# Gram products by groups of two heads, and new slots for parts of the schedule

## What was changed

The rows of the q and k weights are put in another order: head by head, 24 columns of q and then 24 of k, so that 96 columns hold q and k of two heads. The Gram matrix is then two products of 96x96, one for each group, in place of one of 96x192 and one of 96x96. The norms, the logits, the softmax, the factors of the attention matrix and some constants follow this layout. The layer norm's variance uses the tile of ones, with the division put into the scale of the logarithm. Some parts of the schedule get other slots: two of the recurrence's pairs, the four units of v, the group norm of the next image, some of its loads, and the logits and factors.

```diff
+GROUPS = 2
+GCOLS = C // GROUPS
...
-PARAMS = (("ident", C), ("gavg", C), ("center", C), ("chan_avg", C), ("head_mask", C), ("wpfT", C), ("kvrT", 3 * C),
-          ("dw2", TAPS), ("dwv", TAPS), ("tempc", 1), ("lng", 1), ("lnb", 1), ("wdec", 1), ("uc", 1))
+PARAMS = (("ident", C), ("gavg", C), ("center", C), ("head_mask", C), ("wpfT", 2 * C), ("kvrT", 3 * C),
+          ("dw2", TAPS), ("dws", TAPS), ("tempc", 2), ("lng", 1), ("lnb", 1), ("wdec", 1), ("uc", 1))
...
-UNIT_SLOT = [6, 7, 20, 21]
+UNIT_SLOT = [4, 5, 18, 19]
 TAP_SLOT = [9, 24]
 TAP_PARTS = 8
 
 
-BESIDE = {'pairs': [9, 17, 24, 31, 36, 44, 51, 60], 'max': 0, 'diff': 1, 'exp': 2, 'scan': 4, 'weigh': 5, 'sums': 6, 'den': 6, 'num': 7, 'y': 8, 'r': 8, 'sigmoid': 9, 'gate': 11, 'centre': 12, 'square': 12, 'var': 13, 'rstd': 14, 'norm': 15, 'wo': 16, 'last': 17}
+BESIDE = {'pairs': [9, 18, 24, 30, 36, 44, 51, 60], 'max': 0, 'diff': 1, 'exp': 2, 'scan': 4, 'weigh': 5, 'sums': 6, 'den': 5, 'num': 6, 'y': 8, 'r': 8, 'sigmoid': 9, 'gate': 11, 'centre': 12, 'square': 12, 'var': 13, 'rstd': 14, 'norm': 15, 'wo': 16, 'last': 17}
...
-ATT = {'norms': 34, 'logits': 35, 'softmax': 36, 'factors': 36, 'taps': 37, 'matrices': 38, 'largest': 39, 'split': 40}
+ATT = {'norms': 34, 'logits': 36, 'softmax': 36, 'factors': 37, 'taps': 37, 'matrices': 38, 'largest': 39, 'split': 40}
 GN2 = dict(stats=0, mean=1, spread=2, var=3, scale=4, bias=5, copied=6, r=20)
-GN1 = {'stats': 20, 'mean': 23, 'spread': 24, 'var': 25, 'scale': 26}
+GN1 = {'stats': 21, 'mean': 24, 'spread': 25, 'var': 26, 'scale': 27}
 STREAM = 2
-STATS_SLOT = [3, 4, 12, 16]
-LOAD_SLOT = [0, 1, 5, 8, 14, 18, 48, 51]
+STATS_SLOT = [3, 4, 12, 17]
+LOAD_SLOT = [0, 1, 5, 8, 15, 19, 48, 51]
 KEEP_SLOT = 22
-SPLIT_SLOT = [45, 48, 51, 54]
+SPLIT_SLOT = [45, 48, 51, 55]
...
-        logits, bd, m1 = sb("logits", [C, C]), sb("bd", [C, C]), sb("m1", [C, C])
-        expd, rk_diag, rk_row = logits, bd, m1
+        logits, m1 = sb("logits", [C, C]), sb("m1", [C, C])
+        rk_row, attn = m1, sb("attn", [C, GROUPS * C])
+        squares, diag = xn_m2[:, 0:QK], xn_m2[:, TAPS * C:(TAPS + 1) * C]
...
+        def keys_of(t):
+
+            return t.rearrange("p (h s e) -> p h s e", h=HEADS // GROUPS, s=2)[:, :, 1, :]
+
+        def by_head(t):
+            return t.rearrange("p (h e) -> p h e", e=D)
+
+        def group(t, g, n):
+            return t[:, g * n:(g + 1) * n]
+
+        def attn_of(g):
+
+            return attn[:, g * (C + GCOLS):g * (C + GCOLS) + GCOLS]
...
                 m = min(128, NPOS - 128 * i)
                 pe.wait_ge(qk_evac, NQ * b + i + 1)
                 r = qkT[0:m, i % QRING, :]
-                pe.matmul(GRAM[0:C, 0:QK], r[:, 0:C], r[:, 0:QK], start=(i == 0), stop=False)
-                pe.matmul(GRAM[0:C, QK:QK + C], r[:, C:QK], r[:, C:QK], start=False, stop=(i == NQ - 1)).then_inc(gram, 1)
+                for g in range(GROUPS):
+                    mm = pe.matmul(group(GRAM[0:C, :], g, C), group(r, g, C), group(r, g, C), start=(i == 0 and g == 0),
+                                   stop=(i == NQ - 1 and g == GROUPS - 1))
+                mm.then_inc(gram, 1)
...
                     pe.wait_ge(dk_ready, b + 1)
-                    pe.matmul(SMALL[0:C, 0:C], ones[0:C, 0:C], rk_diag[:], start=True, stop=True).then_inc(rk_ps, 1)
+                    pe.matmul(SMALL[0:C, 0:C], ones[0:C, 0:C], diag, start=True, stop=True).then_inc(rk_ps, 1)
                 if slot == ATT["factors"]:
                     pe.wait_ge(bd_ready, b + 1)
-                    pe.matmul(SMALL[0:C, 0:C], wkpT[:], bd[:], start=True, stop=True)
-                    pe.matmul(SMALL[0:C, C:QK], bd[:], wpfT, start=True, stop=True).then_inc(m_ps, 1)
+                    for g in range(GROUPS):
+                        pe.matmul(SMALL[0:C, g * GCOLS:(g + 1) * GCOLS], group(wkpT, g, C), attn_of(g), start=True, stop=True)
+                    for g in range(GROUPS):
+                        mm = pe.matmul(SMALL[0:C, C:QK], group(attn, g, C), group(wpfT, g, C), start=(g == 0),
+                                       stop=(g == GROUPS - 1))
+                    mm.then_inc(m_ps, 1)
...
-                        pe.matmul(bank[4 + d][0:C, :], chan_avg, sq[:, d * CHUNK:(d + 1) * CHUNK],
+                        pe.matmul(bank[4 + d][0:C, :], ones[0:C, 0:C], sq[:, d * CHUNK:(d + 1) * CHUNK],
...
                     act.wait_ge(lg_max, b + 1)
-                    act.activation(expd[:], logits[:], ACT.Exp, bias=att[:, 6:7], accum_out=att[:, 7:8]).then_inc(ex_ready, 1)
+                    for g in range(GROUPS):
+                        ex = group(logits, g, GCOLS)
+                        e = act.activation(ex, ex, ACT.Exp, bias=att[:, 6 + g:7 + g], accum_out=att[:, 2 + g:3 + g])
+                    e.then_inc(ex_ready, 1)
...
-                        act.activation(sq[:], PROJ, ACT.Ln, bias=ln_eps).then_inc(ln_var, 1)
+                        act.activation(sq[:], PROJ, ACT.Ln, bias=ln_eps, scale=1.0 / C).then_inc(ln_var, 1)
...
 
                     dve.wait_ge(gram, NQ * (b + 1))
-                    for n, tile in enumerate((bd, m1)):
-                        o = n * QK
-                        dve.tensor_tensor(tile[:], GRAM[0:C, o:o + C], ident, ALU.mult).then_inc(squared, 1)
-                    for n, tile in enumerate((bd, m1)):
-                        dve.wait_ge(squared, 2 * b + n + 1)
-                        dve.tensor_reduce(att[:, n:n + 1], tile[:], AX, ALU.add).then_inc(nn_ps, 1)
-                    dve.wait_ge(nn_ps, 2 * b + 2)
+                    for u in range(2):
+                        dve.wait_ge(taps_done[u], (TAPS - 1) * (UNITS // 2) * (b + 1))
+                    sq3, gram3 = (t.rearrange("p (g c) -> p g c", g=GROUPS) for t in (squares, GRAM[0:C, 0:QK]))
+                    dve.tensor_tensor(sq3, gram3, ident.unsqueeze(1).to_broadcast([C, GROUPS, C]), ALU.mult).then_inc(squared, 1)
+                    dve.wait_ge(squared, b + 1)
+                    dve.tensor_reduce(att[:, 0:2], sq3, AX, ALU.add).then_inc(nn_ps, 1)
+                    dve.wait_ge(nn_ps, b + 1)
                     dve.tensor_scalar(att[:, 0:2], att[:, 0:2], eps2, None, ALU.max).then_inc(nn_cl, 1)
                     dve.wait_ge(rn_ready, b + 1)
-                    dve.tensor_scalar(att[:, 8:9], att[:, 2:3], tempc, None, ALU.mult)
-                    dve.tensor_scalar(rk_diag[:], ident, att[:, 3:4], None, ALU.mult).then_inc(dk_ready, 1)
+                    for g in range(GROUPS):
+                        dk_g = dve.tensor_scalar(by_head(group(diag, g, GCOLS)), keys_of(ident), att[:, 2 + g:3 + g], None, ALU.mult)
+                    dk_g.then_inc(dk_ready, 1)
+                    dve.tensor_tensor(att[:, 8:10], att[:, 2:4], tempc, ALU.mult).then_inc(rs_ready, 1)
                 if slot == ATT["logits"]:
 
                     dve.wait_ge(rk_ps, b + 1)
                     dve.tensor_copy(rk_row[:], SMALL[0:C, 0:C]).then_inc(rk_sb, 1)
                     dve.wait_ge(rk_sb, b + 1)
-                    dve.scalar_tensor_tensor(out=logits[:], in0=GRAM[0:C, C:QK], scalar=att[:, 8:9], in1=rk_row[:],
-                                             op0=ALU.mult, op1=ALU.mult).then_inc(lg_step, 1)
+                    dve.wait_ge(rs_ready, 2 * b + 1)
+                    for g in range(GROUPS):
+                        lg = dve.scalar_tensor_tensor(out=by_head(group(logits, g, GCOLS)), in0=keys_of(group(GRAM[0:C, :], g, C)),
+                                                      scalar=att[:, 8 + g:9 + g], in1=by_head(group(rk_row, g, GCOLS)),
+                                                      op0=ALU.mult, op1=ALU.mult)
+                    lg.then_inc(lg_step, 1)
                     dve.wait_ge(lg_step, 3 * b + 1)
                     dve.tensor_tensor(logits[:], logits[:], head_mask, ALU.add).then_inc(lg_step, 1)
                     dve.wait_ge(lg_step, 3 * b + 2)
-                    dve.tensor_reduce(att[:, 13:14], logits[:], AX, ALU.max).then_inc(lg_step, 1)
+                    dve.tensor_reduce(att[:, 0:2], logits[:].rearrange("p (g c) -> p g c", g=GROUPS), AX, ALU.max).then_inc(lg_step, 1)
                     dve.wait_ge(lg_step, 3 * b + 3)
-                    dve.tensor_scalar(att[:, 6:7], att[:, 13:14], -1.0, None, ALU.mult).then_inc(lg_max, 1)
+                    dve.tensor_scalar(att[:, 6:8], att[:, 0:2], -1.0, None, ALU.mult).then_inc(lg_max, 1)
                 if slot == ATT["softmax"]:
                     dve.wait_ge(ex_ready, b + 1)
-                    dve.reciprocal(att[:, 14:15], att[:, 7:8]).then_inc(rs_ready, 1)
-                    dve.wait_ge(rs_ready, b + 1)
-                    dve.tensor_scalar(bd[:], expd[:], att[:, 14:15], None, ALU.mult).then_inc(bd_ready, 1)
+                    dve.reciprocal(att[:, 0:2], att[:, 2:4]).then_inc(rs_ready, 1)
+                    dve.wait_ge(rs_ready, 2 * b + 2)
+                    for g in range(GROUPS):
```

(66 more changed lines are left out.)

## What the kernel has to compute

```python
def mdta_forward(x, temperature, w_qkv, w_qkv_dw, w_proj, w_kv, ..., w_kv_dw, w_projf):   # 4 heads, d = 24
    qkv = dwconv3x3(conv1x1(x, w_qkv), w_qkv_dw)
    q, k, v = jnp.split(qkv, 3, axis=1)
    q = l2norm(q.reshape(b, HEADS, d, hw))
    k = l2norm(k.reshape(b, HEADS, d, hw))
    attn = jax.nn.softmax(jnp.einsum('bhds,bhes->bhde', q, k) * temperature, axis=-1)
    out = conv1x1(jnp.einsum('bhde,bhes->bhds', attn, v).reshape(b, c, h, w), w_proj)
    kvf = dwconv3x3(conv1x1(out, w_kv), w_kv_dw)
    ...
    outf = conv1x1(jnp.einsum('bhde,bhes->bhds', attn, vf).reshape(b, c, h, w), w_projf)

# x is (8, 96, 64, 64) float32; _gn is a group norm of 32 groups
x = x + mdta(_gn(x))
x = x + rwkv(_gn(x))
# rwkv: k, v, r = x Wk, x Wv, x Wr; a scan forward and one backward over the 4096 pixels,
# y = (p + e^(u+k) v) / (q + e^(u+k)); h = sigmoid(r) * mean of both; layer norm; Wo
```

## Baseline

| | before |
|---|---|
| median of 3 runs | 1899.61 us (1893.59 to 1899.66) |
| profiled execution | 1893.84 us, span 1891.9 us |
| TensorE (PE) busy | 1561.0 us, 83% |
| VectorE (DVE) busy | 1502.8 us, 79% |
| ScalarE (ACT) busy | 996.3 us, 53% |
| DMA, mean | 46 GB/s |

### One profiled run, no edit

One profiled execution on the slowest core, in us unless ns is written; L12 is line 12 of the kernel. 1 busy time (PEld: TensorE's weight loads), 2 busy tenths in 40 slices (PEclk: granted clock), 3 DMA queues, 4 the chain that ended last, 5 costly groups with the idle time before them and its releaser, 6 DMA issues. The chain is left out here.

```text
span 1891.9 us, 26388 instructions
## 1 busy us (share of the span) xinstructions
PE 1561.0 (83%) x9860; PEld 1034.0 (55%) x9860; DVE 1502.8 (79%) x2073; ACT 996.3 (53%) x1205; POOL 38.5 (2%) x37
## 2 busy tenths in 40 slices
PE   0799988998988998988988898898989898886135
PEld 0795775466744775456744676456754576432011
DVE  5424488997889788887889878898789778898896
ACT  1222254665546654655547565565547565456465
POOL 5000000000000000000000000000000000000000
PEclk9999999999999999899999999899999999886557
DMA  3303210220212120220212120130212111100001
GB/s 79 87 26 84 54 51 21 60 73 10 68 40 79 42 69 21 60 66 18 68 35 65 54 64 22 52 85 17 68 30 63 29 28 41 32 17 17 0 0 33
DMA packets 41073, 86.45 MB, mean 46 GB/s; under 512 B 11856, under 2 KB 18800, under 8 KB 38640
## 3 DMA queue, kind: packets, MB, share of 16 engines
q1 hardware_dynamic: 40944, 84.73, 16.5%
HBM read 36.19 MB, written 12.58 MB: 26 GB/s over the span
## 5 line engine op out<-in xcount | busy, mean ns | idle before, releaser
L643 PE MATMUL banks<-wq_a,x_a 128*128 128x192 f16 (+1 forms) x2376 | 415.7, 247 | 52.4 <-DVE cols L1445 29.9
L643 PE MATMUL banks<-wq_b,x_b 128*128 128x192 f16 (+1 forms) x2376 | 415.2, 246 | 0.0
L886 ACT ACTIVATE qkT<-banks,pix_mask 128x192 f32<-128x192 f32 (+1 forms) x264 | 109.3, 417 | 438.0 <-PE banks L643 437.9
L643 PEld LDWEIGHTS banks<-wq_a,x_a 128*128 128x128 f16 (+1 forms) x2376 | 235.8, 99 | 86.3 <-issue 48.1
L643 PEld LDWEIGHTS banks<-wq_b,x_b 128*128 128x128 f16 (+1 forms) x2376 | 234.1, 99 | 32.9 <-issue 32.8
L1326 DVE TENSOR_TENSOR_SCAN q_run<-ax,q_run,bx 96x512 f32<-96x512 f32 x128 | 157.2, 1268 | 100.6 <-ACT ax L987 98.3
L643 PE MATMUL banks<-v_a,a_a 128*96 128x512 f16 x576 | 224.4, 390 | 0.1
L643 PE MATMUL banks<-v_b,a_b 128*96 128x512 f16 x576 | 223.0, 387 | 0.0
L635 PE MATMUL banks<-xs,kvr_scaled 96*96 96x512 f32 x256 | 128.5, 629 | 47.6 <-ACT kv L876 40.9
L1157 DVE SCALAR_TENSOR_TENSOR v_acc<-xn_m,dws,v_acc 96x378 f32<-96x378 f32 (+3 forms) x256 | 140.2, 593 | 27.4 <-ACT v_acc L914 26.9
L1362 DVE TENSOR_TENSOR_SCAN o_run<-cols,o_run,kv 96x512 f32<-96x512 f32 x128 | 157.2, 1268 | 2.3
(11 more groups left out here) (179 smaller groups left out, 2766.6 us busy)
## 6 DMA issues: line engine op xcount, KB each, us to landing
xst<-x SPq DMA_DIRECT2D x56, 384.0 KB, 3.7
xs<-x SPq DMA_DIRECT2D x15, 768.0 KB, 7.4
x_b<-x_a SPq DMA_DIRECT2D x32, 195.0 KB, 2.5
x_c<-low SPq DMA_DIRECT2D x96, 65.0 KB, 2.0
out<-xs SPq DMA_DIRECT2D x8, 768.0 KB, 4.3
out<-xs SPq DMA_DIRECT2D x14, 384.0 KB, 4.0
v_b<-v_a SPq DMA_DIRECT2D x16, 195.0 KB, 2.5
v_c<-low SPq DMA_DIRECT2D x48, 65.0 KB, 2.1
```

Of the source, the lines that this page charges most:

```text
L643: mm = pe.matmul(dst, stationary, moving, start=(i == 0), stop=(i == n - 1))
L886: act.activation(qkT[0:m, i % QRING, :], QBANK[RING_BANK["q", i]][0:m, 0:QK], ACT.Copy, scale=pix_mask[0:m, i:i + 1]).then_inc(qk_evac, 1)
```

## Measured

Run time went down by 1.5%.

| | before | after |
|---|---|---|
| median | 1896.69 us (4 runs, 1893.59 to 1899.66) | 1868.14 us (4 runs, 1866.60 to 1870.65) |
| ratio | | 0.9851, 95% interval 0.9826 to 0.9875 |
| span of the profiled execution | 1891.9 us | 1865.8 us |

The account below looks back on a forecast made before the run. TensorE was taken to set the pace in slots 0 to 33 of each step. From 1899.6 us, minus 43 for Gram products, plus 10 for lost slack, minus 6 for the softmax wait, gave about 1861 us, range 1846 to 1882.

Parts of the forecast that it names:

- the softmax's wait: Factors of the attention matrix: their 19.5 us wait for the softmax would about half vanish, 5 to 10 us, 6 summed.
- The size of the saving on the products: Gram products in q and k stage: 0.49 us per block falls to about 0.32, about 43 us over 264 blocks.
- hide their weight loads: Gram products: the 96-column product's 0.16 us step shows that it can still hide a float32 weight load.
- TensorE sets the pace: Slots 0 to 33 of each step: TensorE's products follow without a gap, hardly waiting for q and k's evacuation (9.1, 5.5 us).
- The deduction of 5 to 15 us for lost slack: Each step 5.4 us shorter: some gain turns into waits for scans and the recurrence's results; 10 us in the sum.
- The attention chain's added operations: Small operations added on VectorE and ScalarE: about 1 us per image, mostly covered by TensorE's v chunks.
- VectorE's load: VectorE is busy 184.4 us of a 220 us window, so a step shorter by 5.4 us leaves it less slack.
- The strongest way to the other side: Moved slots make VectorE late, TensorE waits and its clock falls: 6 us lost per image, 1905 us; chance of slower 0.03.

## Review

### Why the prediction was right, and where it was not

The time was forecast at 1861 us (1846 to 1882) and measured at 1868.1 us, faster by 28.5 us against a forecast of 38.6. 3 us of that difference is the base: the forecast began at 1899.6 us, the median of three runs, and four runs give 1896.7. The direction and the range held, but the reasoning had a wrong step in the middle, and the number came near because errors of both signs met. For the stages of q and k (from an image's first product of q and k to its first dense chunk of v) 33 us less were forecast and 27.6 measured; for the softmax's wait 6 us less were forecast, and the stages of v and the attention matrix became 6.3 us longer; the output convolution and the tail, which were not in the sum, became 5.3 us shorter.

- **The size of the saving on the products was right.** The forecast took 0.165 us per block off the Gram products, 43 us in all. The starts of products show 0.49 us before and 0.34 us after, 0.15 us per block and 39.6 us over 264 blocks. The shorter products hide their weight loads, as forecast: they start about 0.17 us apart. The first image, which has no recurrence beside it, gives nearly all of it: its q and k stage fell from 78.6 to 73.8 us.
- **"TensorE sets the pace" in the q and k stage was wrong, and this is the step that failed.** It said that the products there follow one another without a gap, from a stretch of 20 us in which TensorE was busy 18.66 us (so idle 1.3), and from two small waits for ScalarE's copy of q and k. It left out that TensorE waited some 12 us in each inner image for ScalarE and VectorE. Some of these results hardly come earlier when TensorE gets faster: the exponentials of one pair start 75.03 us after the start of the fourth image's stage, and 75.46 us before. With the whole new layout and all slots (the places in the schedule) as before, the kernel took 1893.95 us, ratio 1.0001: nothing was gained. Its q and k stages idle 21.9 us more and lose 14 us more to the lower clock, which uses up 36 of the 39.6 us; the other stages cancel to within 3 us. The wait for a bank that ScalarE empties shows it most plainly: 1.01 us with the long Gram product, 1.17 us with the short one, and over the whole kernel 40.9 and 45.3 us in 29 waits.
- **The slots were taken as neutral, apart from the logits and a way to lose.** They are what lets the saving out. Alone, with the old Gram products, they made the kernel 10 us faster (ratio 0.9946), and under them the new Gram products are worth another 16 us (1884.5 to 1868.1; 18 by the ratios), where they were worth nothing under the old ones. That is the main cause of the measured 28.5 us: shorter products together with a schedule in which TensorE waits less for ScalarE and VectorE (72.6 us in the q and k stages of the kernel after, 95.7 us with the same products in the old slots). With the new Gram products, moving only the four units of v gave 5 us and moving only the recurrence's list cost 4 to 5 us, both gave 11 to 13 us; the rest came with the group norm, the logits and the loads, which were not separated further.
- **The deduction of 5 to 15 us for lost slack fits the number by luck.** The q and k stages became 27.6 us shorter for 39.6 us saved, so 12 us were given back. But that is net of what the slots brought: in the old slots 36 us were given back, and the deduction was made with the slots taken as neutral. Its reason, waits for the scans and the recurrence, doesn't account for the 12 us either. Idle time stayed the same (73.8 and 72.6 us), and TensorE lost about 23 us at its lower clock in place of 5. After a wait of 3.57 us for the group variance its products stand 0.16 us apart in place of 0.08, at a granted clock of 0.50: it runs at 1.2 GHz. About half of the 23 us follows this wait, the other half lies at the start of the stages, where the first product waits up to 2.5 us in place of 1.6. In the forecast the clock stood only in the sentence on the other side. The Trainium skill, "TensorE: Matmul & The Clock Gate", section "What's actually happening", says that "the default state is throttled, and activity releases the throttle"; the trace agrees with its fall after the wait. With the new layout in the old slots this is paid a second time: the saving turns into 21.9 us of waiting, and another 14 us go to the lower clock.
- **The forecast that half of the wait at the factors vanishes was wrong.** It grew from 19.5 to 27.6 us, the wait at the matrices from 2.2 to 13.4 us, and that at the product for the largest value fell from 20.4 to 1.7 us. The stages with them became 6.3 us longer. The growth comes with the recurrence's moved list: with the new Gram products and only this list moved the wait at the factors is 44.5 us, with all slots old 21.9 us. The later logits and factors hold it down: put back into their old slots, all else as after, it is 52.2 us and the kernel 0.4% slower.
- **The attention chain's added operations were forecast at about 1 us per image, mostly covered.** With all slots old, the stage of v and the attention matrix became 0.9 us longer in the first image (25.5 to 26.4 us), uncovered, and 0.2 to 0.3 us in the second and fifth; the others grew by 1.7 to 1.9 us, with more time at the lower clock in four of them and more idle time in the last.
- **VectorE's load was named as what makes the gain smaller, and that holds only in small part.** With 81 us of its work taken out of the kernel before, the time stayed (ratio 0.9996), and with the same cut the new Gram products in the old slots brought 6.8 us in place of nothing. In the kernel before, VectorE itself idled 98.3 us for ScalarE's exponentials ahead of the scans. That the order of work on each engine counts more than its amount is what these runs leave; the chain that sets the length of the stage is not shown.
- **The strongest way to the other side did not come about, but its parts were real.** It had the moved slots make VectorE late, TensorE wait for it and its clock fall in the gaps, for 1905 us. The wait at the group variance is up to 3.6 us in each inner image, with a fallen clock after it. Moving that product a slot later only moved the wait to the next Gram product (26.4 us in all) and brought no gain (1874.0 us).

What stays open: how the last 14 us (17 by the ratios), from the kernel with v's units and the recurrence's list moved (1881.9 us) to the kernel after (1868.1 us), divide between the group norm, the loads and the logits. That the clock costs what the granted share says is an account, not an experiment. It closes for the new layout in the old slots (39.6 saved, 21.9 more idle, 14.8 more lost, so 2.9 us, and 3.0 measured), but for the kernel after (39.6 saved, 1.2 less idle, 18 more lost, so 22.8) it falls 5 us short of the 27.6 measured.

### What to carry to other kernels

A high busy share of an engine doesn't say that a saving on it comes out: here TensorE was busy over 90% of the stage, and a saving of 39.6 us on it brought nothing until the schedule moved. Add up its waits for other engines within one period, and ask of each whether its releaser would come earlier too. If it wouldn't, the saving turns into wait; for a bank that another engine empties it did so in full (a wait of 1.01 us became 1.17 us for products shortened by 0.15 to 0.16 us). In a schedule by slots a shorter product and new slots have to be tried together, since here each of them apart showed 0 and 10 us of the 28.

### What the hardware showed that was not expected

The clock fell after a wait of 2.12 us and had not fallen after one of 1.34 us in the same place. In the kernel with the new Gram products in the old slots, this is TensorE's timeline after a wait of 2.12 us for the group norm; in the kernel before that wait was 1.34 us, and the granted clock of the stage stayed at 1.00.

```profile
1148.57 0.24 PE L659 MATMUL banks<-wq_a,x_a 128*128 128x192 f16 x1 [2.12 <-DVE gn L1125]
...
1149.14 0.28 PE L659 MATMUL banks<-wq_b,x_b 128*128 128x192 f16 x1
1149.22 0.36 PE L659 MATMUL banks<-wq_a,x_a 128*128 128x192 f16 x1
1149.38 0.37 PE L659 MATMUL banks<-wq_b,x_b 128*128 128x192 f16 x1
```

The products go on 0.08 us apart for 0.65 us after the wait (granted clock 1.00) and only then 0.16 us apart (0.50). The length of one wait doesn't settle it: in the same kernel TensorE waits 1.81 us for a bank some 30 us into the stage of every inner image (in the second 22 us), and right after it the clock fell in the images 2, 3, 5 and 6 and stayed in the images 4, 7 and 8.
